# Mixture-of-experts tiles woven into the batch loop of a state-space layer, four per step, with the normalised input turned by a round trip through DRAM

## What was changed

There is one program per engine, without loops, of 19 steps of 12 sections. Step s projects batch s, scans and projects back batch s - 1, and adds the residual of, routes and places batch s - 2 (its last scatters fall into the next step): the pipeline is three steps deep where it was seven. Weights are split for two experts per step in steps 0 to 3, from two staging buffers each. Tiles are listed in passes while batches are still being placed: after batches 2, 4, ..., 14 and 15 the whole tiles that are full by then. Each tile is three thirds (first half of the hidden product, second half, output of the tile before), dealt evenly to the sections: no tiles in steps 0 to 4, two each in steps 5 and 6, four each in steps 7 to 16, two in step 17 and the last 25 in step 18. All buffers that tiles shared with batches are now apart from them, the tiles using four PSUM banks of their own; the weighting of a tile's output goes from VectorE to ScalarE. The normalised input is written as fp16 halves `xpair` to a DRAM table and comes back by one transposing DMA per batch; the transposes of it on TensorE are gone. The scan reads its decay by broadcast, three scans of 512 in place of one of 1536, in place. The residual reuses the input buffer (four of them), which was loaded twice before.

```diff
+    FULL = [max(0, TOP * L * (b + 1) // TT - (E - 1)) for b in range(NB)]
+    PASS_AT = [b for b in range(2, NB, 2)] + [NB - 1]
...
+    STEPS = NB + 3
+    per_step = [0] * 5 + [2, 2] + [4] * (NB - 6) + [2]
+    per_step.append(NT - sum(per_step))
...
+    def share(s, k):
+        n = 3 * per_step[s]
+        if s == STEPS - 1:
+            cut = [n * q // 40 for q in range(SECTIONS)] + [n]
+        else:
+            cut = [n * q // SECTIONS for q in range(SECTIONS + 1)]
+        return [divmod(3 * began[s] + t, 3) for t in range(cut[k], cut[k + 1])]
...
+    def stages(s):
+        return [s - n if 0 <= s - n < NB else None for n in range(4)]
+    def experts(s):
+        return (2 * s, 2 * s + 1) if 2 * s < E else ()
...
+            def store_x(b):
+                sp.wait_ge(s_xlo, b + 1)
+                sp.dma_start(x_pairs_v[b], xpair[:]).then_inc(s_xpair, 16)
+            def turn_x(b):
+                sp.wait_ge(s_xpair, 16 * (b + 1))
+                if b >= 1:
+                    sp.wait_ge(s_proj, 2 * NC * b)
+                sp.dma_start_transpose(xT[:], x_pairs[b * L:(b + 1) * L, :]).then_inc(s_xT, 16)
...
+            def normed_x(b):                                   # ScalarE, section 3
+                normed(b, 0, xhat, xb[b % NX], s_a_rstd, s_xhat)
+                act.copy(xpair[:, :, 0:D], xhat[:]).then_inc(s_xhi, 1)
...
+            for s in range(STEPS):                             # VectorE
+                bp, bs, br, bx = stages(s)
+                for k in range(SECTIONS):
+                    if k == 0 and bs is not None:
+                        clipped(bs)
+                    if k == 1 and bs is not None:
+                        scan(bs)
+                    if k == 2:
+                        if bs is not None:
+                            gated(bs)
+                        if bp:
+                            input_stats(bp)
+                    if k in (2, 7) and experts(s):
+                        e = experts(s)[k == 7]
+                        w1_scale(e)
+                        y_bound(e)
+                        w2_scale(e)
+                    if k == 3:
+                        if br is not None:
+                            residual(br)
+                        if bs is not None:
+                            out_clip(bs, 0)
+                    if k == 4 and bp is not None:
+                        x_low(bp)
...
+                    if k == 10 and br is not None:
+                        place(br)
+                        if br in PASS_TILES:
+                            list_tiles(br)
+                    for j, third in share(s, k):
+                        if third == 0:
+                            products(j, 0)
+                            weighing(j)
+                        elif third == 1:
+                            y_low(j, 0)
+                            products(j, 1)
+                        else:
+                            y_low(j, 1)
...
+            for s in range(STEPS):                             # TensorE
+                bp, bs, br, bx = stages(s)
+                for k in range(SECTIONS):
+                    if k in (1, 6) and experts(s):
+                        e = experts(s)[k == 6]
+                        w1_square_sum(e)
+                        w2_square_sum(e)
+                    if k == 2 and bs is not None:
+                        unproject(bs, 0)
+                    if k == 4 and bs is not None:
+                        unproject(bs, 1)
+                    if k in (6, 7) and br is not None:
+                        turn_r(br, k - 6)
+                    if k == 8 and br is not None:
+                        router(br)
+                    if k == 10 and br is not None:
+                        ranks(br)
+                    if k >= 6 and bp is not None:
+                        project(bp, k - 6)
+                    for j, third in share(s, k):
+                        if third < 2:
+                            hidden(j, third, expert(j))
+                        elif j >= 1:
+                            combined(j - 1, expert(j - 1))
+            combined(NT - 1, expert(NT - 1))
```

More of the change, by code:

```diff
@@ L21, with __init__ @@
 X_SCALE = float(1 << X_SCALE_LOG)
[L24 to L50, removed]
+SECTIONS = 12
 class Chain:
[L56 to L60, removed]
+    def __init__(self, eng, sem):
+        self.eng, self.sem, self.n = eng, sem, 0
     def link(self, ins):
         ins.then_inc(self.sem, 1)
-        self.k += 1
-        assert self.k <= self.per
+        self.n += 1
     def wait(self):
-        if not first(self.b, 1) or self.k:
-            self.eng.wait_ge(self.sem, self.per * self.b + self.k)
+        if self.n:
+            self.eng.wait_ge(self.sem, self.n)
     def step(self, ins):
@@ L73, in step @@
         self.wait()
[L75 to L79, removed]
 def build(nc, x, w_in_t, w_out_t, a_log, b_in, c_out, g_in, bias_in, g_out, bias_out,
@@ L372, in w2_part, with scattered, listed @@
             return part[:, :, bass.ds(e * D, D)]
[L374 to L382, removed]
+        def scattered(b, par):
+            return 16 * TOP * CT * ((b + 2 - par) // 2)
+        def listed(j):
+            return 2 * (pass_of[j] + 1)
@@ L384, in _ @@
+        SETUP = 18
         @block.sync
         def _(sp):
[L386 to L404, removed]
@@ L407, in _ @@
+            load_w1(0)
+            load_w2(0)
+            load_x(1)
+            load_w2(1)
             sp.wait_ge(s_padset, 2)
@@ L409, in _ @@
                          pad_rows).then_inc(s_pad, 16)
[L411 to L434, removed]
-                if at := lagged(m, u, RESIDUAL, NB):
-                    b, par, half = at
-                    sp.wait_ge(s_xnew, b + 1)
-                    sp.dma_start(out_v[b], x_res[par][:, :, :]).then_inc(s_out[par], 16)
@@ L460, in load_tile @@
             def load_tile(j):
                 i, n = j % XB, j % TB
+                if j == 0:
+                    sp.wait_ge(s_w1_l, E)
+                    sp.wait_ge(s_w2_l, E)
+                    sp.wait_ge(s_pad, 16)
+                if j in (v[0] for v in PASS_TILES.values()):
+                    sp.wait_ge(s_tiles, listed(j))
+                    for n_ in range(2):
+                        sp.wait_ge(s_rows[n_], scattered(placed_by[j], n_))
+                if j == PASS_TILES[NB - 1][0]:
+                    store_pads()
+                    sp.wait_ge(s_padrow, 16 * E)
@@ L556, in _, with gain, add_bias @@
-            batches(pool, step)
-            for i in range(2):
-                pool.wait_ge(s_out[i], 16 * (NB // 2))
+            def gain(b):
+                pool.wait_ge(s_norm, CT * (b + 1))
+                pool.tensor_tensor(o[:], o[:], gout[:].unsqueeze(1).to_broadcast([P, CT, D]),
+                                   ALU.mult).then_inc(s_gain, 1)
+            def add_bias(b):
+                pool.wait_ge(s_xhat, CT * (b + 1))
+                pool.tensor_tensor(xb[b % NX][:], xb[b % NX][:],
+                                   bout[:].unsqueeze(1).to_broadcast([P, CT, D]), ALU.add).then_inc(s_resb, 1)
@@ L683, in _, with normed, weight_squares @@
-            batches(act, step)
-            act.wait_ge(s_tiles, 3)
-            def gates(j, h, e):
-                i, cs = j % 2, slice(2 * h, 2 * h + 2)
+            def normed(b, n, dst, given, sem_rstd, sem):
+                act.wait_ge(sem_rstd, b + 1)
+                for c in range(CT):
+                    act.activation(dst[:, c, :], given[:, c, :], ACT.Identity, scale=rstd[:, n, c:c + 1],
+                                   bias=nmr[:, n, c:c + 1]).then_inc(sem, 1)
+            def weight_squares(e):
+                i, i2 = (e + 1) % 2, e % 2
+                act.wait_ge(s_stage[i], 16 * (e // 2 + 1))
+                if e >= 1:
+                    act.wait_ge(s_w1_sum, e)
+                act.activation(w1_part(w1l, e).bitcast(BF16), stage[i][:], ACT.Square,
+                               accum_out=squares[:, 0:1]).then_inc(s_w1_sq, 1)
+                act.wait_ge(s_stage2[i2], 16 * (e // 2 + 1))
+                if e >= 1:
+                    act.wait_ge(s_w2_sum, e)
+                act.activation(w2_part(w2l, e), stage2[i2][:], ACT.Square,
+                               accum_out=squares[:, 1:2]).then_inc(s_w2_sq, 1)
@@ new lines, in weighted @@
+            def weighted(j):
+                i = j % 2
+                act.wait_ge(s_mo, j + 1)
+                act.wait_ge(s_weigh, j + 1)
+                if j >= 2:
+                    act.wait_ge(s_add[i], 16 * NG * (j // 2))
+                for g in range(NG):
+                    ins = act.activation(y_out[i][:, g, :], out_bank(j)[:, g * D:(g + 1) * D], ACT.Copy,
+                                         scale=out_scale[i][:, g, :])
+                ins.then_inc(s_yout, 1)
+            for s in range(STEPS):
+                bp, bs, br, bx = stages(s)
+                for k in range(SECTIONS):
+                    if k in (0, 5) and experts(s):
```

(201 more changed lines are left out.)

934 lines of the change are left out of this document (374 added, 560 removed).

## The program it belongs to

```
x: (16, 512, 256); w1: (8, 1024, 256); w2: (8, 256, 512); router_w: (8, 256)

def attn(x):                                   # called with layernorm(x)
    x_proj = clip(layer_norm(x, g_in, b_in) @ W_in.T, -5, 5)      # 768 columns
    x_ssm, gate = split(x_proj, 2)
    h_t = clip(h_(t-1) * decay + x_ssm_t * B * 0.1, -5, 5)        # scan over 512 tokens
    y_t = clip(einsum('bid,id->bi', h_t, C), -5, 5)
    out = clip(y * tanh(gate) @ W_out.T, -5, 5)
    return layer_norm(out, g_out, b_out)

def ffn(x):                                    # called with layernorm(x)
    probs = softmax(x @ router_w.T); top 2 of 8 experts per token
    h = x @ w1[e].T; y = h[512:] * silu(h[:512])
    return sum over the two experts of prob * (y @ w2[e].T)

x = x + attn(layernorm(x)); x = x + ffn(layernorm(x))
```

## The kernel as it stood

| | us |
|---|---|
| median of 3 runs (1140.16 to 1141.88) | 1140.3 |
| the profiled execution's own time | 1140.98 |
| its span in the profile | 1139.2 |
| TensorE (PE) busy | 919.2 |
| VectorE (DVE) busy | 697.0 |
| GpSimd (POOL) busy | 591.4 |
| ScalarE (ACT) busy | 460.8 |

### One profiled run, no edit

The page is one execution under the profiler, slowest core; times in us unless marked ns, Lnnn a source line. Parts: engine busy times, 40 slices in busy tenths (PEclk is TensorE's granted clock), DMA queues, the critical chain, the costliest instruction groups (busy, mean ns, idle before and its releaser), DMA issues.

```text
span 1139.2 us, 23590 instructions
## 1 busy us (share of the span) xinstructions
PE 919.2 (81%) x6780; PEld 722.9 (63%) x6788; DVE 697.0 (61%) x1667; ACT 460.8 (40%) x771; POOL 591.4 (52%) x472
## 2 busy tenths in 40 slices
PE   2687877776777678422399999999999999999994
PEld 2344554444444445321288888888888888888883
DVE  3369999999899999764044444444444444444542
ACT  1666766665566565221132232322323223232231
POOL 1124488788878887886024343343433434333344
PEclk9898889899889998755699999999999999999998
DMA  4222243433333332222425454554545445554450
GB/s 130 64 90 93 93 133 111 127 116 115 112 123 124 115 115 75 82 90 97 128 30 71 59 74 64 71 69 62 70 66 70 66 65 73 67 70 69 67 72 2
DMA packets 157895, 96.57 MB, mean 85 GB/s; under 512 B 103392, under 2 KB 151392, under 8 KB 157792
## 3 DMA queue, kind: packets, MB, share of 16 engines
q1 hardware_dynamic: 131200, 60.97, 21.3%
q0 software_dynamic: 26592, 34.24, 17.8%
HBM read 31.50 MB, written 46.88 MB: 69 GB/s over the span
## 4 chain that ended last, share of the span: by engine, by line
PE 54%; DVE 21%; issue 9%; POOL 6%; ACT 6%; DMA 3%; SPq 1%; DVEq 1%; POOLq 0%; ACTq 0%
PE PO L1317 6%; PE PT L1302 6%; PE PT L1303 6%; PE PT L1305 6%; PE PG L1303 5%; PE PO L1321 5%; PE PG L1305 5%; PE PO L1319 5%; PE PG L1302 5%; DVE state L850 4%; POOL placed_rows L513 4%; DVE pick L1022 3%; PE PG L1164 2%; DVE stats L794 2%; POOL rstd L523 1%
## 5 line engine op out<-in xcount | busy, mean ns | idle before, releaser
L568 POOL DMA_INDIRECT out<-state,r x142 | 221.2, 1558 | 374.8 <-DVE state L1120 333.5
L1101 DVE SCALAR_TENSOR_TENSOR xs<-PT,up_scale,xs 128x512 f32<-128x512 f32 x71 | 53.3, 751 | 247.5 <-ACT xs L692 247.5
L513 POOL DMA_INDIRECT placed_rows<-rbuf,slot x128 | 176.6, 1380 | 41.9 <-issue 40.3
L692 ACT ACTIVATE xs<-PT,w_inv 128x512 f32<-128x512 f32 x71 | 48.8, 687 | 291.3 <-PE PT L1305 291.2
L523 POOL TENSOR_TENSOR rstd<-var,mhalf 128x4 f32<-128x4 f32 x48 | 76.7, 1597 | 99.0 <-DVE var L809 39.9
L1180 PE MATMUL PO<-wo,gate 128*128 128x256 f32 x384 | 103.6, 426 | 18.0 <-DVE o L959 17.7
L1180 PEld LDWEIGHTS PO<-wo,gate 128*128 128x128 f32 x384 | 83.2, 220 | 39.1 <-issue 16.9
L1101 DVE SCALAR_TENSOR_TENSOR xs<-PG,up_scale,xs 128x512 f32<-128x512 f32 x71 | 53.3, 751 | 75.5 <-ACT xs L692 75.5
L1110 DVE TENSOR_TENSOR gate<-xs,gate 128x512 f16<-128x512 f32 x142 | 96.8, 681 | 0.0
L1164 PE MATMUL PG<-xh_t,wih 128*128 128x512 f16 x192 | 64.3, 419 | 32.8 <-ACT xs L663 30.9
L1317 PE MATMUL PO<-w2h,gate 128*128 x568 | 88.7, 276 | 1.4 <-DVE gate L1110 1.4
(11 more groups left out here) (204 smaller groups left out, 2224.5 us busy)
## 6 DMA issues: line engine op xcount, KB each, us to landing
x_in<-x SPq DMA_DIRECT2D x16, 512.0 KB, 4.2
stage<-w_t SPq DMA_DIRECT2D x8, 1024.0 KB, 4.9
x_res<-x SPq DMA_DIRECT2D x16, 512.0 KB, 5.9
out<-x_res SPq DMA_DIRECT2D x16, 512.0 KB, 2.8
stage<-w_t SPq DMA_DIRECT2D x8, 512.0 KB, 5.1
placed_rows<-pad_row SPq DMA_DIRECT2D x9, 266.0 KB, 2.8
out<-state,r POOLq DMA_INDIRECT x142, 3.8
placed_rows<-rbuf,slot POOLq DMA_INDIRECT x128, 2.8
```

The costliest lines, as they stand in the source:

```text
L513: pool.indirect_dma_start(out=placed, out_offset=bass.IndirectOffsetOnAxis(ap=slot[par][:, k, c:c + 1], axis=0), in_=rbuf[par][:, c, :], i ...
L568: pool.indirect_dma_start(out=out_rows, out_offset=bass.IndirectOffsetOnAxis(ap=tb_token[n][:, g, :], axis=0), in_=y_out[i][:, g, :], in_o ...
L692: act.activation(act_tile[i][:, cs, :], GA[h][:, :].rearrange("p (k q) -> p k q", k=2), ACT.Silu, scale=w1_inv[:, bass.ds(e, 1)].bitcast(F ...
L1101: dve.scalar_tensor_tensor(out=act_tile[i][:, cs, :], in0=UP[h][:, :].rearrange("p (k q) -> p k q", k=2), scalar=up_scale[:, bass.ds(e, 1) ...
```

## Forecast, written ahead of the run

TensorE was to bound full steps: 215 us for five steps without tiles, 92 half-filled, 513 for nine full steps, 70 draining, 214 for last tiles and start, 1104 us. Predicted 1100 us, 8 times in 10 between 1020 and 1180.

## Timing with the edit

Change in run time: +15.7%.

The changed kernel takes 1319.4 us (1318.2 to 1321.3, 4 runs) against 1140.4 us: 1.157 times the time before, 95% interval 1.155 to 1.159. The profiled execution's span is 1317.8 us.

What follows compares the result with a forecast made beforehand.

Steps and rivals of the forecast that it cites:

- TensorE's work of a full step (51 us): Full step: 20.0 us of batch work, less 1.6 for input transposes, plus four tiles at 8.15, makes 51 us on TensorE.
- Six us of idle TensorE in a full step: Full step: clip through load must end before the same step's projection, estimated to idle TensorE 6 us, so 57 us.
- First five steps at 43 us each: Steps without tiles, with twice the weights per step and less overlap in a shorter pipeline: 43 us each, 215 us.
- the sum's start of 10 us: A start of 10 us, summed with the last 25 tiles at 8.15 us to 214 us.
- Steps 5 and 6: The two half-filled steps, estimated at 46 us each, 92 us together.
- The end: Two draining steps at 70 us together, then the last 25 tiles at 8.15 us each.
- The way to slower that the forecast named: In-order engines: tile work stretches scan, store, transposing load and projection; 66 us per full step, 1185 us in all.
- A higher granted clock: A granted clock above the 0.87 among the batches would take a little off the time.

## Afterwards

### Why the prediction was wrong

The forecast was faster, 1100 us; the kernel became slower, 1319 us. Its sum, 1104 us, missed by 214 us: 116 us in the full steps and the rest ahead of them and behind them.

- **TensorE's work of a full step (51 us): right in size,** with some luck. It measured 52.6 us. Two readings behind the 51 were off and nearly cancel: the 16.3 us of input transposes among the batches before are those of eight batches (64 transposes, eight a batch), so 2.0 us a batch and not 1.6, and 8.15 us is the time of a tile, of which TensorE works 7.93 us. The same sum with these is 49.7 us.
- **Six us of idle TensorE in a full step: the step that failed.** It measured 17.2 us, and the nine steps 628.6 us where 513 was forecast (116 us of the miss). The forecast named the way that has to end before the projection of the same step (clip, scan, statistics, normalising, store, load), but gave no working for the six us and so took nearly all of that way as hidden behind tile work. It is not: each engine does its list in order, and the list puts a third of a tile between two pieces of the batch. TensorE stood 7.9 us a step before the back projection until VectorE had gated the scan; then VectorE stood (6.91 us in one step) before a tile's product that needs a hidden product TensorE had just begun, and the low half of the input waited behind it; then the store waited behind a tile's load on the DMA queue, which had waited for an output add. With batch work put first on VectorE, eight buffers for tokens and weights in place of four, and store and load of the input issued a section earlier, a full step fell from 69.8 to 60.8 us and the kernel from 1319.4 to 1203.7 us.
- **First five steps at 43 us each: too short by 29 us in all** (215 us and the sum's start of 10 us, counted here). They end at 254 us. Step 4 lasts 44 us though it has neither tiles nor weights and no engine is busy for more than 25.4 us: the longer way of a batch also sets the pace where there are no tiles. Before, a batch came every 28.8 us. Steps 2 and 3, which split weights too, last 52 and 51 us; TensorE waits 8.8 us in each for routing's mask, which VectorE makes behind the low halves of the weights.
- **Steps 5 and 6 (92 us forecast, 121 measured): too short by 29 us.** TensorE waited 27.7 us for gated and loaded rows in them, and 14.5 us once for the rows of the first tile.
- **The end: too short by 40 us.** The two draining steps took 89 us where 70 was forecast, and the last 25 tiles, from 1092.8 us on, 225 us where 204 was; TensorE was busy for 202.9 us of these. What else held the last tiles was not tested.
- **The way to slower that the forecast named was right in its mechanism and too cheap:** the long way through scan, store, load and projection stretched by tile work, priced at 66 us a step and 1185 us in all; the step is 69.8 us, and the price left out what the loop costs in steps with few tiles or none.
- **A higher granted clock: did not come.** It is 0.87 in the full steps, as among the batches before. In the full step from 588 to 659 us TensorE waited for the loaded rows and then ran at 0.51 of its speed, the lower of its two levels (1.2 GHz), from 627.5 to 632.3 us, and at the full 2.4 GHz from 633 us on.

The main cause: the batch loop itself became longer. The pipeline was cut from seven steps to three, and the way of a batch, from clip and scan over statistics, normalising, store and transposing load to projection, now closes inside one step, which the next step waits for. With all tiles moved to the last step, a batch takes 43.6 us where it took 28.8 us before, and the kernel 1368.0 us, 228 us above the kernel before (sixteen batches at 14.8 us more are 237 us). The weaving hides only 6.4 of the 32.6 us of tile work in a full step, so it gives back 49 us, and 179 us are lost. Taking the way through DRAM out of the step, by preparing the input one step ahead, gave 101 us (1218.3 us), and the step without tiles fell from 44.1 to 34.7 us; this and the order of work together gave 144 of the 179 us (1175.0 us). Where the last 35 us come from was not tested. Full steps then hold 51.1 us of TensorE work in 60.1 us, the step without tiles is still 6 us longer than a batch of before, and steps 2 and 3 last over 51 us with every one of the edits. Neither the seven-step pipeline with woven tiles nor the smaller parts of the change were run, such as the one PSUM bank that back projection and routing's transposes now share, where they had three.

The aim of the change is sound by a rule of the Trainium skill (Perfetto Trace Analysis, Optimization Strategy): where a kernel has regimes with different most-contended engines, interleaving them may improve it. The runs agree as far as weaving goes, 1368.0 to 1319.4 us with the same loop; but the loop that made room for it cost more.

### What to carry to other kernels

Before work of one regime is woven into another, measure the receiving loop alone, with nothing woven in: here it had gone from 28.8 to 43.6 us a batch, and that decided the outcome. Prepare the result of a long chain, such as a round trip through DRAM, one step before it is used: here that took 9.4 us off a step without tiles and 7.6 us off a full one, and the wait for the loaded rows was gone. In engines that work in order, put the piece that another engine is waiting for ahead of the woven work, on every queue that it passes, the DMA queue too: the order on VectorE alone gave 35 us, more buffers for the load that held the DMA queue 35 us, and both, with the store and load issued a section earlier, 116 us.

### What was not expected of the hardware

The subtraction that makes the low half of a tile's product on VectorE took 678 to 690 ns in each of 142 calls before, and 994 ns in the mean after (692 ns in the median): 19 calls took over 1 us, up to 3.56 us. Two of them, and GpSimd beside them (timelines of the changed kernel, 637 to 649 us):

```profile
638.95 2.44 DVE L1031 TENSOR_TENSOR stage<-stage,stage 128x512 f16<-128x512 f32 x1 [1.79 <-ACT stage L687]
...
644.14 3.55 DVE L1031 TENSOR_TENSOR stage<-stage,stage 128x512 f16<-128x512 f32 x1 [1.77 <-ACT stage L687]
```
```profile
638.48 2.36 POOL L546 TENSOR_TENSOR o<-o,gout 128x1024 f32<-128x1024 f32 x1 [14.19 <-ACT o L609]
...
644.17 2.96 POOL L551 TENSOR_TENSOR xb<-xb,bout 128x1024 f32<-128x1024 f32 x1
```

Each of the 19 calls ends about half a microsecond after a GpSimd multiplication or addition of 1024 columns has ended (641.39 after 640.84, 647.69 after 647.13). Among the tiles before, GpSimd did no such work, and with all tiles moved behind the batches none of the 142 calls took over 0.7 us. GpSimd operations of four columns, which met 20 other calls, did not lengthen them. The Trainium skill (SBUF — State Buffer, Who interferes with whom) says that a VectorE instruction with two inputs in SBUF contends with a GpSimd instruction that reads SBUF; the 19 long calls agree. What it cost the kernel was not tested; the second call above stands in the chain ahead of routing's mask, for which TensorE then waits 2.3 us.
